# ScalarE in place of VectorE normalises x in a transformer block; GpSimd makes the bias for it

**Trace summary.** How to read it: one execution, slowest core, us unless ns; L and a number is a source line. 1 busy time by engine, 2 the same in 40 slices (tenths; PEclk the granted TensorE clock), 3 DMA queues, 4 the chain that set the end, 5 groups by cost and what they waited for, 6 DMA issues and landing times.

```text
span 189.3 us, 3862 instructions
## 1 busy us (share of the span) xinstructions
PE 168.3 (89%) x1078; PEld 147.2 (78%) x1078; DVE 158.6 (84%) x511; ACT 103.5 (55%) x217; POOL 95.8 (51%) x237
## 2 busy tenths in 40 slices
PE   0589989999999999999999999999999998970593
PEld 0158878889989898879888988989898987960592
DVE  2899999768999879986998699879993897499793
ACT  0721661467716991679356953696269728861140
POOL 4061753472186707680677248643865145099120
PEclk9999999999999999999999999999999999996589
DMA  4788345501000400041002300040002000000205
GB/s 156 188 245 334 113 131 197 164 12 61 0 2 0 160 10 0 0 134 32 0 0 82 84 0 0 5 161 0 0 0 111 2 0 0 3 0 0 111 0 222
DMA packets 6601, 12.86 MB, mean 68 GB/s; under 512 B 1576, under 2 KB 2744, under 8 KB 6592
## 3 DMA queue, kind: packets, MB, share of 16 engines
q1 hardware_dynamic: 6592, 12.76, 20.2%
HBM read 8.56 MB, written 4.19 MB: 67 GB/s over the span
## 4 chain that ended last, share of the span: by engine, by line
PE 36%; POOL 24%; issue 21%; DVE 10%; POOLq 2%; DMA 2%; ACT 1%; SPq 1%; DVEq 0%; ACTq 0%
PE bank L265 6%; PE bank L266 6%; PE bank L267 6%; POOL h_lo L1022 5%; POOL x_all L1017 5%; PE bank L383 3%; POOL newt L999 3%; POOL newt L995 3%; POOL newt L997 3%; PE bank L371 3%; POOL rstd L1001 3%; PE bank L439 2%; DMA wqv_raw<-in_L_cond_Wq 2%; PE bank L354 2%; PE bank L362 2%
## 5 line engine op out<-in xcount | busy, mean ns | idle before, releaser
L995 POOL TENSOR_TENSOR newt<-rstd 128x4 f32<-128x4 f32 x42 | 8.9, 212 | 38.3 <-DVE rstd L533 36.2
L877 ACT ACTIVATE k_exp<-k_exp,k_bias 128x512 f32<-128x512 f32 x16 | 11.4, 716 | 29.7 <-DVE k_bias L605 29.7
L265 PE MATMUL bank<-wqv_hi,xT_hi 128*128 128x512 f32 x64 | 25.5, 399 | 0.0
L267 PE MATMUL bank<-wqv_hi,xT_lo 128*128 128x512 f32 x64 | 25.2, 394 | 0.0
L266 PE MATMUL bank<-wqv_lo,xT_hi 128*128 128x512 f32 x64 | 25.2, 394 | 0.0
L1017 POOL TENSOR_TENSOR x_all<-x_all,bo_all 128x1024 f32 (+1 forms) x8 | 19.1, 2386 | 4.4 <-DVE xhat L583 2.3
L610 DVE TENSOR_REDUCE q_max<-bank 128x8 f32<-128x256 f32 x32 | 13.5, 420 | 8.1 <-PE bank L271 7.4
L889 ACT ACTIVATE y_sb<-y_sb,y_bias,rstd 128x256 f32<-128x256 f32 x28 | 14.5, 591 | 9.5 <-POOL y_bias L1012 9.5
L1022 POOL TENSOR_TENSOR h_lo<-h_full,h_hi 128x512 fp32r<-128x512 f32 x12 | 15.3, 1294 | 7.2 <-ACT h_hi L912 7.2
L383 PE MATMUL bank<-att,qT 128*128 128x132 f32 x128 | 15.9, 277 | 0.5 <-DVE att L628 0.5
L371 PE MATMUL bank<-v_sb,k_sb 128*128 128x128 f32 x128 | 15.7, 276 | 0.0
(11 more groups left out here) (135 smaller groups left out, 482.9 us busy)
## 6 DMA issues: line engine op xcount, KB each, us to landing
x_all<-in_x SPq DMA_DIRECT2D x7, 512.0 KB, 3.3
out<-x_all SPq DMA_DIRECT2D x7, 512.0 KB, 2.8
mask_raw<-in_mask_BxSx_fk SPq DMA_DIRECT2D x8, 256.0 KB, 3.5
w_emb<-in_L_cond_W_emb SPq DMA_DIRECT2D x1, 1024.0 KB, 8.7
x_all<-in_x SPq DMA_DIRECT2D x2, 256.0 KB, 2.7
out<-x_all SPq DMA_DIRECT2D x2, 256.0 KB, 2.1
wk_raw<-in_L_cond_Wk SPq DMA_DIRECT2D x1, 256.0 KB, 3.2
wqv_raw<-in_L_cond_Wq SPq DMA_DIRECT2D x1, 256.0 KB, 3.5
```

What stands on the lines that cost most here:

```text
L265: nc.tensor.matmul(out_ap, lhsT=s_hi, rhs=m_hi, start=c == 0, stop=False)
L267: ins = nc.tensor.matmul(out_ap, lhsT=s_lo, rhs=m_hi, start=False, stop=c == C - 1 and last is None)
L995: nc.gpsimd.tensor_tensor(work[:], rstd[:], rstd[:], ALU.mult).then_inc(step_sem, 1)
```

**Starting point.**

| what | before |
|---|---|
| time, median of three executions | 193.79 us (192.74 to 194.44) |
| span of the profiled execution | 189.3 us |
| TensorE matmuls busy | 168.3 us, 89% |
| VectorE busy | 158.6 us, 84% |
| ScalarE busy | 103.5 us, 55% |
| GpSimd busy | 95.8 us, 51% |
| mean granted clock of TensorE | 0.971 of full speed |

**Reference program.**

```python
xn = layernorm(x) * ln_w + ln_b
q = softmax(xn @ Wq + bq, over the 32 channels of a head)
k = softmax(xn @ Wk + bk + (1 - mask) * -1e6, over the 512 tokens)
v = (xn @ Wv + bv) * mask
att = einsum("bnhd,bnhl->bhdl", k, v)          # 8 heads of 32
y = einsum("bnhd,bhdl->bnhl", q, att)
scale, shift = split(silu(cond) @ W_emb + b_emb)
h = layernorm(y) * (1 + scale) + shift
out = x + silu(h) @ W_out + b_out
```

**Change tried.** ScalarE computes xhat as x * rstd1 + x_bias, with x_bias = -mean * rstd1, which GpSimd makes in two small operations right behind the Newton rounds of x, ahead of h_lo and of the Newton rounds of y. In ScalarE's order the normalisation of sequence i+2 stands in stage i, after the high part of h of i-1 and ahead of the exponential of k of i+1. That of sequence 1 stands ahead of the exponential of k of sequence 0. VectorE's order loses the normalisation of sequences 1 to 7; that of sequence 0 stays there. A new wait keeps VectorE from overwriting the mean before ScalarE has read it.

```diff
--- before.py
+++ after.py
@@ -136,6 +136,7 @@
         q_rsum = sb("q_rsum", [P, T, HEADS])
         y_sb = sb("y_sb", [P, T, D])
         mean_rstd, y_bias = sb("mean_rstd", [P, T]), sb("y_bias", [P, T])
+        x_mean_rstd, x_bias = sb("x_mean_rstd", [P, T]), sb("x_bias", [P, T])
         h_full, h_tanh = sb("h_full", [P, C, S]), sb("h_tanh", [P, C, S])
         h_hi, h_lo = sb("h_hi", [P, C, S], F32R), sb("h_lo", [P, C, S], F32R)
         late_h_hi, late_h_lo = sb("late_h_hi", [P, C, S], F32R), sb("late_h_lo", [P, C, S], F32R)
@@ -177,6 +178,7 @@
             sem("mask_ready"), sem("newton1_step"), sem("rstd1_ready"), sem("newton2_step"), sem("rstd2_ready"),
             sem("yhat_ready"), sem("h_lo_ready"), sem("x_biased"))
         mean_rstd_ready, y_bias_ready = sem("mean_rstd_ready"), sem("y_bias_ready")
+        x_mean_rstd_ready, x_bias_ready = sem("x_mean_rstd_ready"), sem("x_bias_ready")
 
         late_o_copied, late_gate_step, late_out_ready = sem("late_o_copied"), sem("late_gate_step"), sem("late_out_ready")
 
@@ -580,7 +582,7 @@
             def normalise_x(n):
                 dve.wait_ge(rstd1_ready, n + 1)
                 for t in range(T):
-                    nc.vector.tensor_scalar(xhat[:, t, :], x_all[:, bass.ds(n, 1), t, :].rearrange("p a d -> p (a d)"),
+                    nc.vector.tensor_scalar(xhat[:, t, :], x_all[:, n, t, :],
                                             mv1[:, t, 0:1], rstd1[:, t:t + 1], ALU.subtract, ALU.mult).then_inc(xhat_ready, 1)
 
             def rest_of_xT(n):
@@ -767,8 +769,6 @@
                 x_stage, y_stage = x_stages(i + 2), y_stages(i)
                 shift_q(i, 0)
                 shift_q(i, 1)
-                if not first:
-                    normalise_x(i + 1)
                 shift_q(i, 2)
                 if number >= 2:
                     add_out(i - 2, 0)
@@ -777,11 +777,10 @@
                 if second:
                     modulation()
                 copy_k(i)
-                if first:
-                    normalise_x(i + 1)
                 invert_k_sum(i)
                 if stats:
                     x_statistics(i + 2)
+                    dve.wait_ge(xhat_ready, i * T + 2 * T)
                     x_stage[0]()
                 if not first:
                     gate_h(i - 1, 0)
@@ -871,6 +870,13 @@
                     act.wait_ge(xT_mm, n * C + c + 1)
                     nc.scalar.activation(xT_hi[:, c, :], bank[XT_BANKS[c]][:, :], ACT.Copy).then_inc(xT_hi_ready, 1)
 
+            def normalise_x(n):
+                act.wait_ge(x_bias_ready, n)
+                act.wait_ge(xT_mm, n * C)
+                for t in range(T):
+                    nc.scalar.activation(xhat[:, t, :], x_all[:, bass.ds(n, 1), t, :].rearrange("p a d -> p (a d)"), ACT.Identity,
+                                         scale=rstd1[:, t:t + 1], bias=x_bias[:, t:t + 1]).then_inc(xhat_ready, 1)
+
             def exp_k(n):
                 act.wait_ge(k_bias_ready, n + 1)
                 for c in range(C):
@@ -911,7 +917,7 @@
                     act.wait_ge(h_ready, n * C + c + 1)
                     nc.scalar.activation(h_hi[:, c, :], h_full[:, c, :], ACT.Copy).then_inc(h_hi_ready, 1)
 
-            def step(i, first=False, second=False):
+            def step(i, first=False, second=False, more=True):
                 exp_q_and_mask_v(i, 0)
                 exp_q_and_mask_v(i, 1)
                 if not first:
@@ -928,6 +934,8 @@
                 if not first:
                     modulate(i - 1, 1)
                     split_hi_h(i - 1)
+                if more:
+                    normalise_x(i + 2)
                 exp_k(i + 1)
 
             def copy_late_o(b):
@@ -965,11 +973,13 @@
             act.wait_ge(wo_in, 16)
             nc.scalar.activation(wo_hi[:], wo_raw[:], ACT.Copy).then_inc(w_hi_ready, 1)
             act.wait_ge(maskcol_in, 16)
+            normalise_x(1)
             exp_k(0)
             step(0, first=True)
             step(1, second=True)
-            with act.Fori(2, B - 1) as i:
+            with act.Fori(2, B - 2) as i:
                 step(i)
+            step(B - 2, more=False)
             last_step(B - 1)
 
 
@@ -1003,6 +1013,10 @@
 
             def newton_x(n):
                 newton(n, var1, rstd1, newt1, seed1, newton1_step, rstd1_ready)
+                pool.wait_ge(rstd1_ready, n + 1)
+                nc.gpsimd.tensor_tensor(x_mean_rstd[:], mv1[:, :, 0], rstd1[:], ALU.mult).then_inc(x_mean_rstd_ready, 1)
+                await_then(pool, x_mean_rstd_ready, n)
+                nc.gpsimd.tensor_scalar(x_bias[:], x_mean_rstd[:], -1.0, None, ALU.mult).then_inc(x_bias_ready, 1)
 
             def newton_y(n):
                 newton(n, var2, rstd2, newt2, seed2, newton2_step, rstd2_ready)
```

**Effect.** Slower: a run takes 3.9% more time than it did.

The changed kernel took 200.58 us (median of four executions, 199.68 to 202.17), against 193.26 us before (four executions, 192.12 to 194.44). The ratio is 1.039, with a 95% interval of 1.032 to 1.047: slower by 3.9%, some 7.3 us. For the changed kernel the time is 2.08 to 2.44 us above the span.

The account below looks back on a forecast made before the run. The prediction took TensorE to bound the steady stages. To 193.8 us it added 4.2 us at the start and 1.7 us over five stages, giving 199.7 us, with a range of 197.2 to 202.2.

Parts of the forecast that it names:

- the direction: The whole kernel: slower by over 1%, chance 0.90; within 1% 0.06; faster by over 1% 0.04.
- the two places: Time added on the chain at the start, 4.2 us, and in the steady stages, 1.7 us.
- VectorE's freed 1.38 us: Each stage: VectorE loses 1.38 us of work but stands off TensorE's chain, so nothing was counted for it.
- ScalarE's added work: Steady stages: 2.08 us more on ScalarE, absorbed by its 1.84 us of idle time, ending near the key exponential's old start.
- the shift at the start: Start: sequence 0's key exponential, behind sequence 1's normalisation, begins at about 25.5 instead of 20.74, 4.7 us later.
- what VectorE gives back at the start: Start: VectorE, freed of 1.38 us, no longer makes TensorE wait 0.47 us for att, leaving 4.2 us.
- the slack on GpSimd: Stages 0 to 5: GpSimd's 0.38 us wait for VectorE's guess absorbs part of 0.75 us added; bias of y 0.35 us later.
- the sum over the stages: Steady stages: TensorE waits about 0.35 us longer for y in each of five, 1.7 us together.

**Why the prediction was right, and which step of it was wrong.**

**What caused the outcome.** The kernel became 7.3 us slower for two reasons, neither of them ScalarE's 2.08 us of work in a steady stage. With both removed (ScalarE then adds the mean where the bias would stand, so this part of the computation is left out in its right form) and ScalarE still normalising sequences 2 to 7, it took 193.03 us, against 193.73 for the kernel before, measured beside it.

- The larger is the start, 4.63 us at the first key exponential in the traces. ScalarE works in order, and the first key exponential was put behind the normalisation of sequence 1, which waits for the whole of GpSimd's Newton rounds and then takes 2.08 us. VectorE's guess of 1/std for sequence 1 was followed by that exponential after 2.01 us before, and after 6.64 us with the change. With sequence 1 alone given back to VectorE it was 2.01 us again, and the kernel took 195.79 instead of 200.58 us.
- The other is the two small GpSimd operations in each stage, which delay y: the time from stage to stage, the period, went from 19.87 to 20.24 us, and the stages together lost 2.2 us. Added alone to the kernel before, they took the period to 20.52 us and the time from 193.73 to 197.13 us. The changed kernel without them had a period of 19.67 us.

**Held: the direction, the two places and their order of size.** 199.7 us was forecast, with 197.2 to 202.2, and 200.58 us came. TensorE bounds the stages, and VectorE's freed 1.38 us gave nothing back through VectorE's own results (what it gave back through GpSimd is told below). ScalarE's added work fits into its idle time: it ended at 104.04 us, and the key exponential began at 104.40, having waited 0.36 us for VectorE.

**Held: the shift at the start.** The forecast was a key exponential 4.7 us later by the change; it was 4.63 us. In the trace it was 6.27 us later, because VectorE's guess was already 1.64 us late. That part comes from when transfers land and from GpSimd's long addition holding VectorE. The guess was 1.1 to 1.9 us later in the traces of all five other kernels, which are the same program up to it, so it can't be put down to the change. How much of the 4.63 us reaches the time depends on TensorE's clock at the start: with the GpSimd operations left out of both, putting sequence 1 back on VectorE gained only 2.4 us (195.47 to 193.03), and the profile of the quicker one has TensorE at 0.57 of full speed between 18 and 22 us, which cost it about 1.5 us.

**Missed: what VectorE gives back at the start.** The forecast took off 0.47 us, since TensorE would no longer wait for att. That wait did vanish, but the time was not gained: TensorE, idle for 2.27 us ahead of the transposes of k, had a lower granted clock for a while. This is the changed kernel between 28 and 32 us: its busy time per engine, and, as the last number but two, the granted clock, 0.57, a mixture of the two levels of 1.2 and 2.4 GHz (it was 1.00 between 23 and 27 us of the kernel before).

```profile
28.00:32.00 4.00, 3.09 (x14) 2.70 (x15) 2.15 (x7) 3.66 (x11) 1.54 (x1) 0.57 0.37 131
```

In that stretch eight transposes of q took 1.60 instead of 1.09 us. Of 0.47 us, 0.16 was left (a shift of 6.23 us at the transposes of q, 6.07 us at the product with att).

**Wrong: the slack on GpSimd.** The forecast had the bias of y come 0.35 us later in a stage, as 0.75 us of added operations less 0.38 us in which GpSimd waited for VectorE's guess and which were taken for slack. In the trace it came 0.37 us later in the three middle stages, so the net was right by luck: the reason was wrong, and a second error made up for it. These are GpSimd and then VectorE of the kernel before, from their timelines (h_lo is the low part of h, which GpSimd makes between the Newton rounds of x and those of y):

```profile
94.07 2.55 POOL L1022 TENSOR_TENSOR h_lo<-h_full,h_hi 128x512 fp32r<-128x512 f32 x2
...
95.38 1.26 DVE L601 TENSOR_TENSOR k_shift<-k_max,bk_col 128x2 f32<-128x2 f32 x1
96.56 0.16 DVE L529 TENSOR_SCALAR bits<-var 128x4 int32<-128x4 int32 x1
96.67 0.16 DVE L605 TENSOR_TENSOR k_bias<-bk_col,k_shift 128x2 f32<-128x2 f32 x1
96.75 0.17 DVE L533 TENSOR_SCALAR rstd<-bits 128x4 int32<-128x4 int32 x1
```

GpSimd's h_lo ends at 96.62. VectorE's k_shift, an operation of 0.16 us, lasts 1.26 us and ends at 96.64, and the guess follows it. So the guess that GpSimd waits for is itself held until GpSimd's h_lo has ended; whatever moves h_lo moves the guess. In the changed kernel h_lo starts 0.69 us later, counted from the first Newton operation of x, and two operations are held, the second up to its end (104.27):

```profile
102.22 0.82 DVE L527 TENSOR_SCALAR var<-mv 128x4 f32<-128x4 f32 x1
...
103.08 1.22 DVE L531 TENSOR_SCALAR bits<-var 128x4 int32<-128x4 int32 x1
```

GpSimd's idle time fell from 0.38 to 0.31 us: only 0.07 us was absorbed. The Trainium skill ("SBUF — State Buffer", section "Who interferes with whom") says that VectorE and GpSimd share a pair of ports under an exclusive lock, taken for a whole instruction, and that a VectorE instruction with two SBUF inputs contends with a GpSimd instruction that reads SBUF. The trace agrees for k_shift, which has two SBUF inputs: 1.26 in place of 0.16 us. The shift of bits, with one, was held as well, and GpSimd's small operations beside VectorE's normalisation were at most 0.1 us longer.

What made up for it is a gain that the forecast had not counted. These are GpSimd's Newton rounds of y in a middle stage of the kernel before, while VectorE normalised x (98.73 to 100.11):

```profile
98.91 0.28 POOL L999 TENSOR_SCALAR newt<-newt 128x4 f32<-128x4 f32 x1 [0.20 <-POOL newt L997]
99.27 0.25 POOL L1001 TENSOR_TENSOR rstd<-rstd,newt 128x4 f32<-128x4 f32 x1
99.60 0.24 POOL L995 TENSOR_TENSOR newt<-rstd 128x4 f32<-128x4 f32 x1
99.92 0.25 POOL L997 TENSOR_TENSOR newt<-newt,var 128x4 f32<-128x4 f32 x1
```

In all kernels without that normalisation they take 0.19 to 0.20 us each. From the first of them to ScalarE's normalisation of y it is 4.32 instead of 4.57 us (104.58 to 108.90, against 97.00 to 101.57). The balance is 0.69 - 0.07 - 0.25 = 0.37 us. With the two operations and VectorE's normalisation both there, the period grew by 0.65 us; with neither, it fell by 0.20 us.

**Mis-sized: the sum over the stages.** 1.7 us was forecast, 0.35 us in each of five, and 2.2 us measured: 0.36 to 0.38 us in each of the three middle stages, but 0.57 and 0.58 us in the first and the last of the five. In those two there was almost nothing to give back. Their Newton rounds had taken 4.37 and 4.36 us before, though VectorE normalised x beside them, as here from 58.97 us:

```profile
59.34 0.19 POOL L999 TENSOR_SCALAR newt<-newt 128x4 f32<-128x4 f32 x1 [0.20 <-POOL newt L997]
59.62 0.20 POOL L1001 TENSOR_TENSOR rstd<-rstd,newt 128x4 f32<-128x4 f32 x1
```

So 0.69 - 0.07 - 0.05 = 0.57 us arrives. VectorE's normalisation beside them is needed for the stretch but isn't enough; it began 1.5 us behind the first Newton operation in these two stages and 1.7 in the others, and what decides stays open.

The traces thus account for 4.63 - 0.16 - 0.04 + 2.23 = 6.7 us (0.04 us being the difference between the shifts at the exponential and at the transposes of q). Another 0.3 to 0.6 us lies outside the span, by which the time exceeds it (2.08 to 2.44 us after, 1.74 to 1.83 before); its cause stays open. The measured difference has an interval of 6.1 to 9.0 us.

**What to carry to other kernels.**

An idle stretch of an engine must be looked at in each stage that the order touches, the first above all: an operation that waits for a slow chain takes every later operation of its engine with it, and one sequence out of seven made most of this loss. A wait "for" another engine is slack only if that engine isn't held in turn by the one that waits; look whether a short operation there lasts far too long and ends with a long one here. When work moves from VectorE to ScalarE, what it frees can also be GpSimd's time beside it (0.25 us in three stages here, next to nothing in two), and what it adds must be kept off the chain that TensorE waits on.

**What the runs showed of the hardware.**

- A VectorE operation on 128x2 or 128x4 elements, 0.16 us long elsewhere, lasted 1.21 to 1.27 us under GpSimd's h_lo in all six traces, and ended within 0.03 us of it where the two were compared. It happened with two SBUF inputs (k_shift) and with one (the shift of bits). In the three kernels with the two added GpSimd operations an earlier one, the one that writes var, took 0.82 to 0.85 us as well. An operation on 512 elements that takes one input from PSUM and one from SBUF (the masking of k) took 0.65 us beside h_lo, no longer than elsewhere (0.65 to 0.69).
- In the other direction the effect was small or absent: GpSimd's operations of 0.20 us took 0.24 to 0.30 us beside VectorE's normalisation in three stages and 0.19 to 0.23 us in two. One operation of the normalisation lasts 0.41 us, so none of them waited out a whole one.
- At the end of the kernel before, five operations of VectorE on 128x4 elements (the guess and four Newton operations for the last y) lasted 1.11 to 1.19 us each while GpSimd worked on 128x512 elements, and 0.16 us each once it had ended at 175.81. All five stand on the chain that ends last, in the changed kernel too.
- At the start, a 2.4 us addition on GpSimd cost VectorE between about 1 us and 2.1 us, depending on which of its operations met it.
